# One plain pair instead of two ahead of the pairs by seven products, the third h sum between two readings, and the weight sums of the first pairs regrouped

**Profile.** One profiled execution on the slowest core, in us unless ns is written; L12 is line 12 of the kernel. 1 busy time (PEld: TensorE's weight loads), 2 busy tenths in 40 slices (PEclk: granted clock), 3 DMA queues, 4 the chain that ended last, 5 costly groups with the idle time before them and its releaser, 6 DMA issues.

```text
span 1643.6 us, 25834 instructions; the slowest of 8 cores (1638.7 to 1643.6 us)
## 1 busy us (share of the span) xinstructions
PE 1544.0 (94%) x8036; PEld 738.6 (45%) x8036; DVE 966.3 (59%) x2056; ACT 669.7 (41%) x1125; POOL 189.2 (12%) x301
## 2 busy tenths in 40 slices
PE   6878999999999999789999999999999999999995
PEld 3434454545445444334444444444444444444442
DVE  1323244453435544577776866877776787787752
ACT  1246554545424324334443344434444434444421
POOL 3111100010000001001111110111111111010101
PEclk9989999999999999999999999999999999999997
DMA  9946465766326559213222231331322223131101
GB/s 149 205 148 173 147 188 179 212 199 199 103 81 198 158 180 282 90 39 78 65 80 62 65 103 40 87 81 39 103 65 82 61 65 103 39 103 40 38 15 52
DMA packets 59462, 180.53 MB, mean 110 GB/s; under 512 B 6976, under 2 KB 15168, under 8 KB 59328
## 3 DMA queue, kind: packets, MB, share of 16 engines
q0 software_dynamic: 33552, 111.69, 26.3%
q1 hardware_dynamic: 21168, 50.41, 10.5%
q10 hardware_dynamic: 4608, 16.78, 2.5%
HBM read 147.39 MB, written 41.94 MB: 115 GB/s over the span
## 4 chain that ended last, share of the span: by engine, by line
PE 73%; DVE 10%; issue 7%; DMA 6%; ACT 2%; POOL 1%; DVEq 1%; ACTq 0%; POOLq 0%
PE bank L1421 19%; PE pav L1449 14%; PE pav L1360 13%; PE bank L1332 12%; PE pav L1461 5%; PE bank L1316 5%; DMA big<-enc 3%; DMA med<-w1t 3%; DVE stats L998 2%; PE bank L1390 2%; PE bank L1293 2%; DVE med L942 1%; PE bank L1413 1%; DVE stats L972 1%; DVE big L1120 1%
## 5 line engine op out<-in xcount | busy, mean ns | idle before, releaser
L1421 PE MATMUL bank<-big,med 128*128 128x512 fp8e4 x2048 | 476.8, 381 | 0.0
L807 ACT ACTIVATE big<-bank,stats 128x512 f32<-128x512 f32 x256 | 174.0, 691 | 365.1 <-PE bank L1421 350.1
L1421 PEld LDWEIGHTS bank<-big,med 128*128 128x128 bf16 x2048 | 194.6, 98 | 216.2 <-issue 18.9
L1332 PE MATMUL bank<-big,med 128*128 128x512 bf16 (+3 forms) x1152 | 251.5, 364 | 1.4 <-DVE med L880 1.4
L1360 PE MATMUL pav<-big,med 128*128 128x512 bf16 x1056 | 233.1, 379 | 0.8 <-ACT med L714 0.8
L998 DVE TENSOR_REDUCE stats<-big 128x1 f32<-128x512 f32 x256 | 170.1, 683 | 92.4 <-ACT big L807 75.4
L1449 PE MATMUL pav<-big 128*128 128x512 fp8e4 x832 | 189.0, 384 | 26.9 <-DVE big L1125 26.9
L727 ACT CAST med<-bank 128x1024 bf16<-128x1024 int8 x160 | 161.3, 1010 | 17.3 <-PE bank L1390 16.8
L1360 PEld LDWEIGHTS pav<-big,med 128*128 128x128 bf16 x1056 | 102.8, 98 | 121.3 <-issue 1.1
L1332 PEld LDWEIGHTS bank<-big,med 128*128 128x128 bf16 x1152 | 107.6, 98 | 104.1 <-issue 4.6
L900 DVE TENSOR_SCALAR_CACHE_REDUCE med<-bank 128x512 f32<-128x512 f32 x84 | 57.9, 691 | 154.2 <-PE bank L1332 149.6
(11 more groups left out here) (110 smaller groups left out, 1445.4 us busy)
## 6 DMA issues: line engine op xcount, KB each, us to landing
y1pre_h<-med ACTq DMA_DIRECT2D x32, 512.0 KB, 4.6
med<-w1t SPq DMA_DIRECT2D x32, 512.0 KB, 6.2
med<-w1t POOLq DMA_DIRECT2D x32, 512.0 KB, 4.7
med<-w2t POOLq DMA_DIRECT2D x32, 512.0 KB, 5.8
med<-w2t SPq DMA_DIRECT2D x32, 512.0 KB, 4.3
med<-y1pre_h POOLq DMA_DIRECT2D x32, 512.0 KB, 4.3
med<-enc POOLq DMA_DIRECT2D x32, 512.0 KB, 5.7
med<-b2b_i POOLq DMA_DIRECT2D x32, 512.0 KB, 7.4
```

The costliest lines, as they stand in the source:

```text
L807: q.activation(hbig(sup), bank[pf.slot[i, sup]][:, :], AF.Gelu, scale=s1c[:, i % 2:i % 2 + 1]).then_inc(s_g, 1)
L1332: mm = t.matmul(b[:, 0:w], encR(e)[:, 128 * (qi % 4):128 * (qi % 4 + 1)], efm(e, 512 * s, 512 * s + w), start=(e == 0), stop=(e == 7))
L1421: mm = t.matmul(bank[pf.slot[i, sup]][:, :], xf[:, 128 * d:128 * (d + 1)], w1tb(d)[:, 512 * sup:512 * (sup + 1)], start=False, stop=(d == 7))
```

**Starting point.**

| what | value |
|---|---|
| time, median of 3 runs | 1645.87 us (1645.08 to 1646.43) |
| the profiled execution: its time, its span on the slowest core | 1645.11 us, 1643.6 us |
| spans of the 8 cores | 1638.7 to 1643.6 us |
| busy: TensorE, VectorE, ScalarE, GpSimd | 1544.0, 966.3, 669.7, 189.2 us |
| chain that ended last: TensorE, VectorE, issue, DMA | 73%, 10%, 7%, 6% |
| a plain pair, start of its first product (775.25) to that of the next pair (834.53) | 59.28 us |
| the first pair by seven products, P1 to P1 (834.53 to 894.56) | 60.03 us |
| its P7, 16 matmuls, after a wait of 2.49 us; P6 just before | 5.17 us; 3.62 us |
| busy in the 59 us from 745 to 804 (pair 1): TensorE, VectorE, ScalarE | 59.00, 45.71, 20.98 us |
| one weight sum on VectorE | 2.28 us |
| TensorE's longer waits in pair 0 (at 688.11, 704.43, 711.27) | 4.89, 1.73, 4.42 us |
| last output stores issued; end of the span | 1633.99 and 1635.28; 1643.6 |

**Computes.**

```python
# per core: enc [4096, 1024], R [1024, 1024], W1 [4096, 1024], W2 [1024, 4096]
x = layernorm(enc + causal_attention(enc, R))      # softmax((x R) x^T + mask) x
def bitlinear(x, W, b):
    w_scale = clip(mean(abs(W)), EPS)              # ternary weights: -1, 0, 1
    Wq = clip(round(W / w_scale), -1, 1) * w_scale
    x_scale = clip(max(abs(x), axis=-1), EPS)      # 8-bit integers per token
    xq = round(x * 127 / x_scale) * (x_scale / 127)
    return xq @ Wq.T + b
h = gelu(bitlinear(x, W1, b1))                     # [4096, 4096]
out = layernorm(x + bitlinear(h, W2, b2))
```

**Modification.** One plain pair comes first, where there were two, so fourteen pairs go by sevens. The third h sum stands between the readings of P1 and P2, where it stood behind ysum, two reductions and variance. The weight sums ran six to a pair in pairs 0, 1 and 2; now four are in pair 0 and twelve, in twos, in pair 1. A gelu waits for the one quantization that reads its buffer, where it waited for all four of the tile. At the end, the last plain pair is read ahead of epi_b, its first tile is finished and stored ahead of the second, and one square moves behind the first transposed tiles.

```diff
-NPL = 2
+NPL = 1
             # gpsimd_prog
                 if p >= 2:
+                    if p == NP + 1:
+                        out_store(2 * (p - 2))
                     rstd_second(2 * (p - 2) + 1)
-                    out_store(2 * (p - 2))
+                    if p <= NP:
+                        out_store(2 * (p - 2))
                     out_store(2 * (p - 2) + 1)
             # scalar_prog, gelu and the loop
-                if sup == 0 and i >= 1:
-                    q.wait_ge(s_hq, 4 * i)
+                if sup % 2 == 0 and i >= 1:
+                    q.wait_ge(s_hq, 4 * (i - 1) + sup // 2 + 1)
...
-                        if sup == 0 and i % 2 == 0 and p >= 2:
+                        if sup == (4 if i == NT else 0) and i % 2 == 0 and p >= 2:
                             square_second(2 * (p - 2) + 1)
             # vector_prog
+                if plain:
+                    read_tile(2 * r, 0)
+                    read_tile(2 * r, 1)
                 if r >= 1:
                     epi_b(2 * r - 1)
...
-                if p < 3:
-                    weight_sum(6 * p)
+                if p == 1:
+                    weight_sum(4)
+                    weight_sum(5)
...
-                if p < 3:
-                    weight_sum(6 * p + 1)
+                if p == 1:
+                    weight_sum(6)
+                    weight_sum(7)
+                if 2 <= p <= NP:
+                    final(2 * p - 4)
                 if p >= 2:
-                    final(2 * p - 4)
                     final(2 * p - 3)
                 if win:
                     read_part(r, "P1")
+                    h_sum(r, 3)
                     read_part(r, "P2")
...
                 if plain:
-                    read_tile(2 * r, 0)
-                    read_tile(2 * r, 1)
                     epi_a(2 * r, rd[2 * r, 1])
...
-                if win:
-                    h_sum(r, 3)
                 if a < NT:
                     red(a, 6)
...
                 if a < NT:
                     quant_h(a)
+                if p == 0:
+                    weight_sum(0)
...
                 if plain:
                     epi_b(2 * r)
+                    final(2 * r)
                     read_tile(2 * r + 1, 0)
                     read_tile(2 * r + 1, 1)
```

More of the change, by code:

```diff
@@ L1198, in vector_prog @@
                         variance(a + 2)
-                if win:
-                    h_sum(r, 3)
                 if a < NT:
                     red(a, 6)
-                if p < 3:
-                    weight_sum(6 * p + 2)
+                if p == 1:
+                    weight_sum(8)
+                    weight_sum(9)
                 if a < NT:
@@ L1219, in vector_prog @@
                     red(b, 1)
-                if p < 3:
-                    weight_sum(6 * p + 3)
+                if p == 0:
+                    weight_sum(1)
+                if p == 1:
+                    weight_sum(10)
+                    weight_sum(11)
                 if a + 2 < NT:
@@ L1229, in vector_prog @@
                     red(b, 3)
-                if p < 3:
-                    weight_sum(6 * p + 4)
+                if p == 0:
+                    weight_sum(2)
+                if p == 1:
+                    weight_sum(12)
+                    weight_sum(13)
                 if early:
@@ L1248, in vector_prog @@
                     red(b, 6)
-                if p < 3:
-                    weight_sum(6 * p + 5)
+                if p == 0:
+                    weight_sum(3)
+                if p == 1:
+                    weight_sum(14)
+                    weight_sum(15)
                 if b < NT:
```

**Forecast.** The prediction took TensorE to bound the feed-forward stage and summed 1645.9 - 29.8 + 6 - 3.3 - 3 + 6 - 6 = 1615.8. It forecast 1616 us, 8 in 10 between 1606 and 1630.

**Outcome.** The edit saved 1.7% of the run time.

The changed kernel takes 1616.5 to 1619.0 us, 1617.9 in the mean, against 1645.9 before: the ratio is 0.983, with a 95% interval of 0.9813 to 0.9847. (Some executions of these kernels take some per cent longer, with a lowered clock on one half of the chip, as two of this one did with 1838 and 1866 us; the whole times of the experiments are means without them.) 1616 was predicted.

A forecast was written before the change was run, and what follows sets the result against it.

The forecast's parts named there:

- its wait before P7 is the gain: Feed-forward stage: TensorE waits almost only for VectorE's third h sum before P7, 26.9 us in 12 waits, 2.19 a pair.
- 29.8 us come back: Pairs by sevens: moving the third h sum ahead of the reading of P2 takes back 29.8 us.
- 6 are lost to a new wait: Each pair: ysum, square, gelus and quant_h 1.2 us later, first h transposition 2.2 earlier; 0.5 us new wait, +6.
- -3 for the start of pair 0: Start of pair 0: weight sums leave the crowded stretch where TensorE waits 4.89, 1.73 and 4.42 us; estimated -3 us.
- +6 for the crowding: Pair 1: twelve weight sums instead of six put 13 us more on VectorE, busy 45.7 of 59; +6 us.
- -3.3 for the pair: One more pair by sevens: 55.98 us in place of a plain pair's 59.28, saving 3.3 us.
- The end, -6: Last pair: reading first starts the last 64 matmuls some 4 us sooner, last store goes out alone; together -6 us.
- The clock: Pairs by sevens, summed whole: 12 take 697.5 us, 25.8 above 12 x 55.98, the wait itself being 2.19 a pair.

The follow-up runs named there:

- run 5: Not a follow-up run: words of "moved to run 5 us earlier", said of the third h sum in the changed kernel.

**Why the prediction was right.**

The kernel became 28 us faster because one VectorE instruction per pair, the third h sum, was moved to run 5 us earlier (22.2 us after the start of P1 in place of 27.2). With that edit alone the kernel before went from 1646.3 to 1620.0 us; with that edit alone undone the changed kernel took 1645.5. The edits of the last pair gave another 7 us, and the regrouped weight sums with the early pair by sevens took about 5 back.

- **TensorE bounds the stage, and its wait before P7 is the gain.** Right. P7 needs the third sum, and VectorE made it behind the tile sum ysum, two reductions and variance. Behind ysum ScalarE makes a square and then a gelu, and VectorE's second reduction waits 1.2 us for that gelu, so the sum, behind it in program order, began at 921.73, when P6 had just ended, and P7 waited 2.2 us. Between the two readings, with nothing slow ahead of it, it ended at 918.3, where P7 came at 921.1. Twelve pairs took 702.0 us (834.53 to 1536.54) and take 677.2 (838.59 to 1515.76). From the timeline before, ysum, the square, the gelu and the reduction that waited for it:

```profile
917.23 1.22 DVE L942 SCALAR_TENSOR_TENSOR med<-med 128x1024 f32<-128x1024 f32 x1
...
918.72 1.06 ACT L709 ACTIVATE junk<-med 128x1024 fp8e4<-128x1024 f32 x1 [5.93 <-DVE med L942]
...
919.78 0.67 ACT L807 ACTIVATE big<-bank,stats 128x512 f32<-128x512 f32 x1
...
920.55 0.69 DVE L998 TENSOR_REDUCE stats<-big 128x1 f32<-128x512 f32 x1 [1.19 <-ACT big L807]
```

- **29.8 us come back, 6 are lost to a new wait.** Right in size: 12 pairs at the 55.98 us that the prediction gives a pair without the wait would be 671.8, so 5.4 us are lost. The place was only half right. The prediction named the square, the gelus and quant_h, delayed by 1.2 us; in the pair read quant_h came 0.6 us later, counted from P1 (926.07 against 925.11). It ends a wait of TensorE in only 3 of the steady pairs, at 0.2 to 0.4 us. In nearly every pair it is ScalarE's copy of the transposed h, 0.2 us late. The copy overwrites what the fourth h sum reads, and that sum stands behind quant_h.

- **The weight sums and the extra pair by sevens.** This is the step that was mis-sized. The prediction gave -3 for the start of pair 0, +6 for the crowding and -3.3 for the pair, -0.3 together. Between mm1 of tile 0 and the product of pair 2 the slowest core has 164.7 us in place of 159.0, +5.7, and the medians of the eight cores 163.1 in place of 159.0, +4.2; with two plain pairs and six weight sums to a pair again, and all else as changed, the kernel took 1611.7 us instead of 1617.9. The start gained more (5.8), but in pair 1 two sums in a row stand before the last reduction of each tile, quant_h came 3.46 and 5.14 us late for the transposition, and on the slowest core each of these waits was followed by matmuls at 1.2 GHz. With only the number of plain pairs put back and the crowding kept, the stretch up to P1 of pair 3 took 218.5 us (median of eight cores), against 219.4 changed and 214.4 with the sums spread. The crowding costs, and the pair by sevens placed in it brings nothing.

- **The error in that step.** It set the busy time of VectorE (45.7 us and 13 more, of 59) against the length of the pair, called it full, and put +6 on that without saying what would wait for what. The 45.7 were moreover read from 745 to 804, across two pairs; in the stretch of pair 0's product, 716 to 775, VectorE was busy 40.8. Over the same stretch of the changed kernel, the 66 us from 708 to 774, in which ten of the twelve sums were made and the first wait fell, it was busy only 51.7. What counted was the work placed directly ahead of quant_h.

- **The end, -6.** Right, -7.2: the last plain pair is read before ScalarE's square of the tile before is waited for, so the last 64 matmuls start at once and take 13.98 us, not 16.33. With these edits alone the kernel took 1640.0 us beside 1647.0. The parts add up. From mm1 of tile 0 to the end, by medians of the eight cores, the kernel before takes 968.5 us; the sum alone took 26.2 off, the end alone 7.6, and the crowding with the early pair by sevens puts 5.4 on: 940.1, and the changed kernel takes 940.2. That the forecast came out within 2 us is in part luck: on the slowest core the two crowded pairs cost 11.5 us where 2.7 stood in the sum, 8.8 too little, and against that stand the start (-5.8 for -3), the end (-7.2 for -6), the steady pairs (-24.8 for -23.8) and 1.7 us by which the unchanged attention stage happened to end sooner.

- **The relaxed gelu waits.** The prediction gave them no term, and they have none: with them put back the kernel took 1619.1 us in place of 1617.9, a ratio of 0.9833 in place of 0.983, which is no difference within the noise.

- **The clock.** The prediction took the P7 that runs slower behind its wait as an extra beside the wait and summed by pairs, which was sound. The trace of before has it behind only 2 of 12 waits on the slowest core (5.17 and 5.30 us instead of 3.61), and behind 19 of 96 on all eight. The first of the two, from TensorE's timeline, and then the first stretch behind such a wait beside one behind a wait of 2.19 us without it (columns as above, the granted clock is the third number from the end):

```profile
863.37 5.17 PE L1449 MATMUL pav<-big 128*128 128x512 fp8e4 x16 [2.49 <-DVE big L1125]
```

```profile
863.00:869.00 6.00, 5.63 (x21) 2.07 (x22) 5.51 (x12) 0.00 (x0) 1.40 (x2) 0.72 0.69 156
...
923.00:927.00 4.00, 3.90 (x21) 1.63 (x22) 3.51 (x9) 0.00 (x0) 1.22 (x2) 1.00 0.91 205
```

**What to carry to other kernels.**

When the bounding engine waits for the same instruction in every round, look at what that instruction's own engine does just before it: if it sits behind work that itself waits for the bounding engine, a move of a few places can be worth more than saved work: here one moved instruction per pair gave 26 us. Then look at what moves back in its stead. And price extra work on a partly idle engine by the chain it is put into, here the last reduction to quant_h, and not by the engine's busy share over the round.

**What the runs showed of the hardware.**

A wait of TensorE can cost more than its own length, since the clock may fall behind it, and the length alone doesn't tell whether it does. On the eight cores of the changed kernel none of the 156 waits of 0.2 to 1.6 us between 680 us and the end was followed by matmuls at the lower clock, all 16 of 2.7 to 3.1 us were, only 3 of the 8 of 3.46 to 3.48 us, and all 8 of 5.13 to 5.15 us. In the kernel before it was 19 of the 96 waits of 2.2 to 2.6 us ahead of P7. Nothing here shows what decides it among equal waits. The wait of 3.46 us has both sides: on the slowest core the granted clock from 751 to 755 us was 0.50 (1.2 GHz), 8 matmuls took 3.62 us instead of 1.89, and pair 0 took 66.2 us; on a core without the fall it was 1.00 in the same stretch, and pair 0 took 62.9.

Back to back at full clock 64 matmuls of 512 columns start within 13.81 us (1571.32 to 1585.13), 215.8 ns each. After the wait of 3.46 us on the slowest core, 8 of them start within 3.42 us (751.31 to 754.73), 427.5 each. The Trainium skill, in "TensorE: Matmul & The Clock Gate", section "Wait — 56ns, not 53.3ns?", gives 215.7 ns warm and 426.7 ns cold for this size; the trace agrees with both.
